# Shared expert and combine as one pipeline, router logits as rows over experts, and mixer tiles turned in a later step

### What is the reference?

```python
x = x + ssm(ctx, layernorm(x), L0)      # mixer m0, gated by silu(z) with z = layernorm(x)
x = x + moe_with_shared(layernorm(x))   # 32 experts, 4 per token, and one shared expert
x = x + ssm(ctx, layernorm(x), L1)      # mixer m2
x = x + soft_moe(layernorm(x))          # 8 experts, logits xf @ Wg + bg
x = x + feature_attention(layernorm(x))
x = x + moe_narrow(layernorm(x))        # 64 experts, 8 per token
x = x + cross_attention(layernorm(x))
x = x + feed_forward(layernorm(x))
# mixer, per step t of 512 and per one of 16 states n
state = state * exp(d_t * A) + (d_t * u_t) * B_t;  y_t = sum_n(state * C_t)
y = (y + D * u) * silu(z);  out = swapaxes(y, 1, 2)
# first mixture, h = layernorm(x): result is h + routed + shared, with xn = rmsnorm(h) * w
logits = xn @ gate_w.T;  topk of softmax;  routed[tok] += expert_out * weight
shared = (silu(xn @ shared_gate_w) * (xn @ shared_up_w)) @ shared_down_w
```

### What does the change do?

**Combine (s1).** The loops are written out. Four output banks `psO` in place of two, four row buffers in place of two (RING), two `hT`, two `z`; the 128x64 slot numbers are cast once. DVE makes z of the next tile ahead, does the 4 tiles of group i, the two gate products of group i, and only then adds the shared expert's output of group i - 1. PE's down product of tile j in group i waits for DVE's addition of tile j in group i - 1. The pieces of DVE's order, first one loop turn's end before, then the second group's end now:

The core of the diff:

```diff
@@ layer_norm, ACT
-                with act.Fori(0, NT // 2) as i:
...
+                for r in range(NG):
+                    with act.Fori(r * 2, r * 2 + 2) as i:
...
+                    if router and r:
+                        router.logits.copy_rows(act, r - 1)
+                if router:
+                    router.logits.copy_rows(act, NG - 1)
@@ layer_norm, PE
-                    if router and t:
-                        router.logits_of(pe, t - 1, zT, taken)
+                    if router and t % Q == 0 and t:
+                        router.logits.rows_of(pe, t // Q - 1, zT, taken, router.wg)
+                    if router and t % Q == 1 and t > 2 * Q:
+                        router.logits.turn_back(pe, t // Q - 2)
                 if router:
-                    router.logits_of(pe, NT - 1, zT, taken)
+                    router.logits.turn_back(pe, NG - 2)
+                    router.logits.rows_of(pe, NG - 1, zT, taken, router.wg)
+                    router.logits.turn_back(pe, NG - 1)
@@
+class Logits:
...
+    def rows_of(self, pe, r, zT, taken, wg):
...
+        for k in range(KD):
+            last = pe.matmul(self.psL[:], wg[:, k, :], zT[:, k, r * Q * P:(r + 1) * Q * P], start=(k == 0), stop=(k == KD - 1))
...
+    def copy_rows(self, act, r):
+        act.wait_ge(self.rows_done, r + 2)
...
+        act.activation(self.rows[:, r % 2, :], self.psL[:], ACT.Copy).then_inc(self.rows_copied, 1)
+    def turn_back(self, pe, r):
+        E = self.E
+        pe.wait_ge(self.rows_copied, r + 2)
+        for j in range(Q):
...
+            pe.transpose(self.psR[:, t // self.per, at:at + E], self.rows[:, r % 2, j * P:(j + 1) * P],
+                         self.g.ident[0:E, 0:E]).then_inc(self.done, 1)
@@ mixer, PE
-                        if m < 2 and b:
-                            turn_output(b - 1, 2 * m)
                         if m == 0:
                             skip_path(b)
-                            if b:
-                                turn_output(b - 1, 1)
+                        if m == 8 and b:
+                            for lt in range(LT):
+                                turn_output(b - 1, lt)
...
-                        if m == 1 and b:
-                            turn_output(b - 1, 3)
@@ mixer, ACT
-                        if n == (14 if more else 7):
+                        if n == (14 if more else 12):
                             gates(b)
@@ mixer, DVE
-                        if b and n in (2, 3):
-                            add_output(b - 1, 2 * n - 4)
...
-                        if b and n in (2, 3):
-                            add_output(b - 1, 2 * n - 3)
+                        if b and n == 9:
+                            for lt in range(LT):
+                                add_output(b - 1, lt)
@@ combine_and_shared_expert
-    FT, G = F // P, 512
+    FT, G, RING = F // P, 512, 4
...
-        psO = st.ps("psO", [P, 2, D])
+        psO = st.ps("psO", [P, GT, D])
@@ PE
-                        pe.wait_ge(added, (i * GT + j - 1 if j else i * GT) + 1)
+                        if i:
+                            pe.wait_ge(added, (i - 1) * GT + j + 2)
@@ DVE
+                norm(0)
+                for i in range(NG):
                     for j in range(GT):
                         t = i * GT + j
...
+                        if t + 1 < NT:
+                            norm(t + 1)
+                        add_rows(t)
                     for f in range(FT):
...
+                        gate(i, f)
+                    if i:
+                        for j in range(GT):
+                            add_shared(i - 1, j)
+                for j in range(GT):
+                    add_shared(NG - 1, j)
```

148 lines of the change are left out of this document (91 added, 57 removed).

### What does the profiler show before the change?

One profiled execution on the slowest core, in us unless ns is written; L12 is line 12 of the kernel. 1 busy time (PEld: TensorE's weight loads), 2 busy tenths in 40 slices (PEclk: granted clock), 3 DMA queues, 4 the chain that ended last, 5 costly groups with the idle time before them and its releaser, 6 DMA issues. The chain is left out here.

```text
span 5046.4 us, 51703 instructions
## 1 busy us (share of the span) xinstructions
PE 4201.0 (83%) x16355; PEld 2832.9 (56%) x16355; DVE 3249.4 (64%) x4291; ACT 1839.2 (36%) x3161; POOL 1922.7 (38%) x1596
## 2 busy tenths in 40 slices
PE   6878677999965898658988776898887999999698
PEld 2333246777732333245767534455765888888577
DVE  6988844555554989956687726222774777777632
ACT  3545314444402544422111122111654555555422
POOL 3555452121142656503233104111544666666100
PEclk8888869999987888869999896999998999999899
DMA  2111005555541111000101000999872222222100
GB/s 75 36 34 30 20 34 171 194 185 188 177 125 60 40 36 32 27 29 14 44 29 37 12 20 34 282 308 284 305 269 67 76 79 80 77 77 68 50 1 33
DMA packets 202411, 471.81 MB, mean 93 GB/s; under 512 B 27305, under 2 KB 29225, under 8 KB 196720
## 3 DMA queue, kind: packets, MB, share of 16 engines
q1 hardware_dynamic: 168368, 357.25, 21.8%
q0 software_dynamic: 33856, 112.22, 7.1%
HBM read 368.10 MB, written 101.29 MB: 93 GB/s over the span
## 5 line engine op out<-in xcount | busy, mean ns | idle before, releaser
L667 POOL TENSOR_TENSOR m_h<-m_du,m_b_rows 128x1024 f32<-128x1024 f32 x256 | 602.5, 2379 | 456.9 <-PE m_psY L720 296.7
L926 DVE TENSOR_TENSOR_SCAN m_h<-m_psD,m_h 128x512 f32<-128x512 f32 x512 | 591.6, 1204 | 72.7 <-ACT m_psD L837 67.3
L720 PE MATMUL m_psY<-m_h,ident 128*128 128x512 f32 x1024 | 533.9, 665 | 0.4 <-DVE m_h L931 0.4
L837 ACT ACTIVATE m_psD<-m_delta,m_A 128x512 f32<-128x512 f32 x512 | 349.9, 690 | 452.9 <-DVE m_h L926 436.6
L720 PEld LDWEIGHTS m_psY<-m_h,ident 128*128 128x128 f32 x1024 | 205.3, 210 | 278.4 <-issue 276.3
L1081 POOL DMA_INDIRECT e_xg<-z_rows,e_idx x128 | 125.9, 983 | 487.0 <-PE e_psT L1108 424.1
L931 DVE TENSOR_TENSOR m_h<-m_h,m_psC 128x2048 f32<-128x2048 f32 x128 | 290.4, 2269 | 19.1 <-PE m_psC L715 18.6
L714 PE MATMUL m_psC<-m_c_high,m_pick 48*128 48x512 f32 x128 | 69.2, 541 | 205.5 <-DVE m_h L931 205.3
L128 POOL TENSOR_TENSOR e_h_low<-e_hidden,e_h_high 128x512 fp32r<-128x512 f32 x64 | 93.1, 1456 | 379.9 <-ACT e_h_high L1881 379.8
L2585 ACT ACTIVATE a_pT_high<-a_psT 128x512 fp32r<-128x512 f32 x256 | 152.2, 594 | 217.6 <-PE a_psT L2490 217.6
L2651 DVE TENSOR_REDUCE a_top<-a_psS 128x1 f32<-128x512 f32 x256 | 175.5, 686 | 80.6 <-PE a_psS L2116 80.6
(11 more groups left out here) (426 smaller groups left out, 11205.4 us busy)
## 6 DMA issues: line engine op xcount, KB each, us to landing
m_b_rows<-m_rows_of_b SPq DMA_DIRECT2D x128, 256.0 KB, 3.1
e_wa<-in_L_ffn_w SPq DMA_DIRECT2D x32, 1024.0 KB, 6.1
slot_rows<-e_out SPq DMA_DIRECT2D x32, 1024.0 KB, 4.2
e_wa<-in_L_ffn_w_gate SPq DMA_DIRECT2D x64, 384.0 KB, 5.3
e_wa<-in_L_ffn_w_up SPq DMA_DIRECT2D x64, 384.0 KB, 6.7
e_wb<-in_L_ffn_w_down SPq DMA_DIRECT2D x64, 384.0 KB, 9.9
e_wb<-in_L_ffn_w SPq DMA_DIRECT2D x32, 512.0 KB, 6.5
slot_rows<-e_out SPq DMA_DIRECT2D x64, 256.0 KB, 9.9
```

Source lines behind the costliest of these rows:

```text
L667: pool.tensor_tensor(h[:, s % SLOTS, ets, :], du[:, b % 2, ets, :], b_rows[:, n % 4, :].unsqueeze(1).broadcast_to([P, 2, L]), ALU.mult).th ...
L720: last = pe.matmul(psY[:, et, :], g.ident[:], h[:, s % SLOTS, et, :], start=False, stop=(n == NS - 1), skip_group_check=True)
L837: act.activation(psD[:, k % 2, :], delta[:, b % 2, et, :], ACT.Exp, scale=A[:, et, n:n + 1]).then_inc(decayed, 1)
L926: dve.tensor_tensor_scan(row, psD[:, et % 2, :], row, 0.0, ALU.mult, ALU.add).then_inc(scanned, 1)
```

### What were the times without the change?

| | us |
|---|---|
| median of 3 runs (5036.99, 5062.84, 5063.83) | 5062.84 |
| the profiled execution | 5048.12 |
| its span in the trace | 5046.4 |
| mixer m0; m2 | 0 to 617; 1567 to 2174 |
| n1; e1; s1 | 617 to 769; to 1418; to 1567 |
| n3; e3 begins | 2174 to 2243; 2243 |
| n5 | 3021 to 3160 |

### What was expected?

Bounds: in the combine a chain of waits with no engine full, in the norms PE's low clock, in the mixers mostly DVE's scans and weighings. Combine -37, norms -5, mixers -15: -57 from 5048.1 gives 4991 us, range 4965 to 5036.

### What happened to the run time?

The kernel now needs 1.1% less time.

The changed kernel takes 4990.25 us (median of 4 runs, 4988.89 to 4998.77), the kernel before 5049.91 in the runs beside it (median of 4, 5031.58 to 5063.83): a ratio of 0.989, 95% interval 0.9852 to 0.9928. The forecast was 4991, range 4965 to 5036. The profiled execution of the changed kernel took 4998.77 us, with a span of 4997.0.

The account below looks back on a forecast made before the run.

Parts of the forecast that it names:

- -37: Combine: DVE's waits for down product and gathers, 55.3, less 8.2, 7 and 3 that stay.
- the last group's remainder: Combine: the last group has no next group to hide its down product, so 7 us of wait stay.
- 3 were allowed: Combine: 3 us of gather waits stay beside the first gather's 8.2.
- POOL is nearly as slow as DVE: Combine: POOL's gathers, 1.25 each, some 5.6 a tile with waits against DVE's 5.3, so some gather waits stay.
- the prediction's cover: Combine: DVE's some 23 us per group cover PE's 20.6 to 23 for gate, up and down products.
- the forecast +4.3: n5: first choose also waits for the third group's logits, 3.5, and six more tiles, so it starts 4.3 later.
- -5.9: n1: transposes, logits and turns back take 28 against 33.6, so DVE's wait for the count ends 5.9 earlier.
- long moving operands bring it back: Norms: 512-column moving operands raise PE's clock; first `rows_of` at 5.4 us, the rest at 3.5.
- the rival that the rule gave: Norms stay at 1.2 GHz, as transposes don't raise the clock: +39 there, 5035 in all; chance 0.07.
- 6 were forecast: Mixers: 6 us gained at each of three batch boundaries with a front that lost 9.1 to late decays and C.
- the one that had escaped before: m2: the other batch boundary with a front, which lost only about 3 there, gains 0.3.
- +1.7 in each mixer: Last batch of each mixer: no hole hides the additions, 5.3 with overlap less 3.6 taken out, 1.7 longer.

Follow-up runs that it names:

- experiment 4: Changed kernel with two row buffers instead of four and additions behind the own group's products: 5018.54 us, combine 139.6 by DVE's times.
- experiment 7: Changed kernel with the turn back of a group put ahead of the next group's logits on PE: 4975.68 us, n5 122.7 instead of 126.8.
- experiment 6: Kernel before with the widening of steps 9 and 10 moved behind the additions: 5004.28 us, m0 607.7 and m2 603.4.
- 10: Kernel before with the changed combine, 128-column weights in the old logits and the widening behind the additions: 4952.03 us, ratio 0.9808.
- 11: As 10, with turned tiles moved to steps 11 to 13, in the last batch to 8 to 11: 4951.56 us, ratio 0.9818.
- experiment 5: Kernel before with router weights repeated to 128 columns as moving operand of the old logits: 5013.48 us, n3 59.4 instead of 73.6.
- experiment 12: Changed kernel, no edit, run again on the chip of 10 and 11: 5002.03 us, ratio 0.9918.
- experiment 3: Changed kernel with the shared expert's output added behind the same group's gate products, four banks and row buffers kept: 5026.58 us, combine 123.2.

### Why was the prediction right, step by step?

**Combine: right in sum (-38.8 for -37), wrong in two terms.** The down product's wait went as forecast, and the last group's remainder was 3.4 and not 7. But 14.3 of gather waits stayed behind the first where 3 were allowed, and 7.7 and 7.9 in the other two profiles: the step "POOL is nearly as slow as DVE" took 1.25 per gather from the trace before, and in the tighter stage it was 1.35 to 1.39. In the slowest of the three POOL's issues bound what remains; in the other two DVE also waits 5.1 for PE's gate and up products, which the prediction's cover (PE 20.6 to 23 for a group, DVE 23) put at nothing. These misses were made up by a term that the prediction left out, the 7.5 us of the rest of the rewriting (experiment 4).

**Norms: right in sign, n1 and n3 larger than forecast, for a reason that was only half right.** n5's +3.1 is the forecast +4.3 with its cause: experiment 7 gave it back. n1 was forecast at -5.9 (33.6 less the 28 of its own sum is 5.6); its first wait for the counts ended 8.5 earlier and its table of slots 8.3 earlier. Some 2 of that are the count itself, which took 3.0 from its start to DVE's next instruction where it had taken 5.1 (659.39 to 662.43, and 674.80 to 679.92 in the earlier trace rows); the sum had left it as it was. `n_mask`, which was to be in time, ended PE's wait before the count, but cost only 0.76. The other 6 of its 14.5 belong to the kernel before: from that table to PE's first work of e1 21.1 us passed in its profile, 14.8 in the changed kernel and also in experiment 6, which has the old routers. Eleven of the fourteen profiles have 14.8 to 15.4 there and three (before, 10 and 11) some 21, old and new routers among both; what decides it isn't shown. The reading "long moving operands bring it back" was too narrow: operands of 128 columns go with it in experiment 5, and transposes alone in n4 of the changed kernel, which has no router:

```profile
2815.00:2818.00 3.00, 2.94 (x13) 2.43 (x14) 3.00 (x6) 1.19 (x2) 0.00 (x0) 0.50 0.00 0
2821.00:2824.00 3.00, 2.52 (x16) 1.66 (x17) 1.77 (x4) 2.39 (x4) 0.00 (x0) 0.99 0.00 0
```

What the rows show is PE with nothing but transposes, first at 0.50 and six us later at 0.99. The Trainium skill, "TensorE: Matmul & The Clock Gate", section "Part 4: PE-mode transpose", has it that the full rate doesn't engage for PE's transpose mode. These rows disagree, if the kernel's transposes run in that mode, which no row tells; and the rival that the rule gave, norms that stay at 1.2 GHz, did not come about (1.00 from 640 on in n1). What the kernel before had beside the transposes, logits of 32, 8 and 64 columns, is what kept it at 1.2 GHz, as experiment 5 shows, where PE's instructions differ in the columns alone, and the change helped by taking them away.

**Mixers: the mechanism was right where the low clock came, the last batch mis-sized.** Boundaries with a front gained 5.4, 5.7 and 5.4 where 6 were forecast, and the one that had escaped before went from 137.4 to 137.7 where 0.3 less was forecast (batch sums of DVE's weighings: 143.3 to 137.8, 143.3 to 137.5, 143.3 to 137.9). The step that failed is "+1.7 in each mixer" for the last batch: it lost 3.5 and 4.0. The four turns cost 5.7 and 5.8, near the 5.3 forecast, but taking them from steps 1 to 3 gave back only 2.2 and 1.8 there, not 3.6. That is most of the 3 by which m2 missed. ACT's gates, moved from n = 7 to n = 12, cost nothing, as forecast: one step of 9.42 us before and now.

**What agreed by chance.** That the median came within 1 us of the forecast is not to be put to its account: e5 differs by as much as 37 us between profiles (367.9 to 405.0), and the six runs of experiment 12 had a median of 5002, a ratio of 0.992 to the kernel before. The six stages' 68, 69 and 60 us in three profiles stand beside 58; in the changed kernel's first profile a gain 10 larger than forecast met a slower e5 (15.6) and 3 in the other stages, which left 49 of it.

**Left open.** The first batch of m0 took 131.6 in experiments 3, 4 and 12 and 123.8 to 124.0 in eight other profiles, with the same code of that batch: the widening falls into a long stretch of low clock there or not (0.52 from 158 to 179 in experiment 3, 0.94 at the same place of the changed kernel's first profile, 156 to 177). That is most of what sets the 60 of experiment 12 apart from 68 and 69. PE in experiment 3:

```profile
156.01 1.12 PE L734 MATMUL m_psA<-m_x_dbl,m_w_dt 16*128 16x512 f32 x2 [2.60 <-ACT m_x_dbl L848]
...
160.12 2.07 PE L734 MATMUL m_psA<-m_x_dbl,m_w_dt 16*128 16x512 f32 x2
```

```profile
158.00:179.00 21.00, 21.00 (x25) 6.15 (x23) 12.11 (x10) 11.11 (x17) 5.89 (x4) 0.52 0.22 61
```

The same holds for the old mixers. PE's idle time before the widening is 2.59 at all six places of the kernel before, but only at three of them was the clock low for some 20 us behind it. In experiment 5, with the same mixers, the second batch of m2 escaped as well (137.4 instead of 143.3). The 20 us behind the widening there, of the kernel before and of experiment 5:

```profile
1855.00:1875.00 20.00, 20.00 (x24) 6.14 (x25) 12.72 (x10) 10.42 (x17) 7.29 (x4) 0.54 0.22 68
```

```profile
1834.00:1854.00 20.00, 20.00 (x37) 6.63 (x37) 16.79 (x13) 12.88 (x20) 11.40 (x6) 0.83 0.23 68
```

So the idle time alone doesn't decide, and some of what both mixer edits gained is owed to the profile that they are compared with: m2 took 605.8 in experiment 5, less than the 613.0 of the changed kernel and only 2.4 more than in experiment 6. What decides it wasn't tried; with the widening behind the additions the long low stretch occurred in none of three profiles, where the first batch of m0 took 122.7 or 122.8.

### What carries over to other kernels?

Where TensorE shows 1.2 GHz while it is busy, look at what lies between its dense instructions: here 128 columns of moving operand in small matmuls, up to 16 times the columns, made a tile's same instructions 1.8 times as fast (2.45 to 1.33 us), and setting ready matmuls (four records) ahead of one that waits gave more than moving a whole piece of work. A piece that is moved into an idle stretch must bring its buffers with it: through one bank its parts go one by one, and each waits for the other engine. And before a stage's difference is put to a change, take the same stage from several profiles, an untouched one among them.

### What was not expected of the hardware?

In n3 of the kernel before PE was busy all of a stretch of 30 us at a clock of 0.50 and never left it; with 128 columns per logits matmul the same order of instructions ran at 0.93 on the mean. An unchanged stage that waits for its transfers, e5, differed by 37 us between profiles of kernels that share its code, and by 15 between three of the same kernel. With one idle time of 2.59 us and one order of code, PE's clock fell for some 20 us behind it in some batches and for 3.4 or 6.8 in others. And a gather took POOL 1.25 us in the kernel before and 1.35 to 1.39 in the changed one, where DVE waits less; that DVE is the reason isn't shown.
